# Two families of one-hot tiles in a graph kernel's frame loop, made by one comparison each against numbers kept in PSUM

## The chip, the cores and the metric

The kernel runs on one core of one Trainium2 chip. The metric is the device time of one execution in microseconds. A core has TensorE (PE in the profile, its weight loads PEld), VectorE (DVE), ScalarE (ACT), GpSimd (POOL) and SyncE (SP); each runs its own instruction stream in order, and they meet at semaphores. SBUF is the working memory of 128 partitions, PSUM the memory that TensorE writes, eight banks of 512 numbers per partition here.

## The reference, cut to what matters

A graph of 3125 nodes with 64 features and 103,125 edges, sorted by their row (`dst`), passes four layers, each with a residual and a layer norm.

```
L0: msg = sum_r (x[src] * (type == r)) @ W0[r]; out = segment_sum(msg, dst)
L1: agg = segment_sum(x[src], dst) / max(deg, 1); out = [agg, x] @ W.T + b
L2: out = segment_sum(x[src] * weight, dst)
L3: five products of the same weighted sum in a chain, differences, one dense layer, PReLU
x = layernorm(x + layer(x)) after each of them
```

Layer 0 needs, for every edge, the row of x @ W0[type] that belongs to its source and type. The later layers are products with the same sparse matrix (counts for L1, weights for L2 and L3), which the kernel builds once, as dense tiles in HBM.

## The kernel before, in words

Edges are worked in tiles of 128, one edge on each partition. Four tiles make a frame (G = 4); there are 202 frames. For each frame the kernel does two jobs.

The sums job (`frame_sums`) builds a piece of the dense matrices. A source is split in two: its number inside a chunk of 125 nodes, and a key that names the row relative to the frame's first row, and the chunk. VectorE makes a one-hot of the source number for each of four tiles, `sel_f` (line 1010, 128 numbers per partition), and a one-hot of the key, `key_b` (line 1014, 175, 225, 250 and 275 numbers wide, bf16). ScalarE scales the keys by the edge weights (`key_w`, line 741) and copies the source one-hots to bf16 (line 745). TensorE multiplies them (line 1417) into two PSUM banks, one for weights and one for counts. Then VectorE adds the first row of the frame to what is staged already (`first_node`, lines 989 and 990), ScalarE copies the rest out (lines 734 and 735), and SyncE stores each finished block of 125 rows to HBM (line 527). Two sets of buffers alternate, so VectorE makes the one-hots of frame f before it collects the sums of frame f - 1.

The rows job (`frame_rows`) adds up layer 0. GpSimd gathers 128 rows of 256 bytes for each tile with an indirect DMA (line 646), into a ring that holds two blocks of 28 tiles. VectorE makes a one-hot of each edge's row inside its block, `dsel` (line 1022, four instructions of 128 numbers), and TensorE multiplies it with the gathered rows (line 1427). After seven frames the block's sums are turned into place (lines 996 to 1005 and 1401).

The order is written out by hand. A loop of 12 trips handles 16 frames each: in every eight frames of sums, seven carry a frame of rows behind them. Ten more frames follow in straight code, seven of them with rows, so 175 frames of rows (700 tiles) lie in this part. On VectorE a frame is: wait for TensorE to have done with the buffer, `sel_f` x4, `key_b` x4, `first_node` of the frame before, `dsel` x4. The last 106 tiles of rows are done after it, between TensorE's work for layer 1 (line 1508). All one-hots compare `iota_f`, a tile in SBUF that holds 0 to 511 on each partition, with one number per partition; a comparison with a tile's numbers is one `tensor_scalar`, so four tiles take four.

Before layer 1 can end, every block must be stored and read back (line 558); layers 2 and 3 stream the stored matrices from HBM (lines 562 and 1584).

Of the kernel before, what the change touches and what calls it, by code (L numbers as in the profile page):

```python
# [7 lines left out]
ALU = mybir.AluOpType  # L8
# [3 lines left out]
P = 128  # L12
# [19 lines left out]
G = 4  # L32
# [10 lines left out]
KF = 7  # L43
# [11 lines left out]
ROWS = 2 * KF * LOOPS  # L55
# [59 lines left out]
def build(nc, x_in, src_in, dst_in, type_in, weight_in, rel_w, l1_w, l1_b, fc_w, fc_b, prelu_a, out):  # L115
    with ExitStack() as ctx:
# [3 lines left out]
        def sem(name):  # L120
            return ctx.enter_context(nc.semaphore(name))
# [69 lines left out]
        dsel = body.take([P, 2, G, P])  # L191
        e_stage = body.take([P, 2, ST, 3])
        d_stage = body.take([P, 2, NT])
        iota_f = body.take([P, 512])
# [34 lines left out]
        sel_f = body.take([P, 2, G, P])  # L229
# [61 lines left out]
        ps = ctx.enter_context(nc.psum_tensor("ps", [P, 8, 512], F32))  # L291
# [40 lines left out]
        self_ready = sem("self_ready")  # L332
# [9 lines left out]
        dsel_ready = sem("dsel_ready")  # L342
        rel_done = sem("rel_done")
# [5 lines left out]
        spread_step = sem("spread_step")  # L349
        ones_set = sem("ones_set")  # L350
        flag_ready = sem("flag_ready")
        x_tables = sem("x_tables")
        x_step = sem("x_step")
        x_reset = sem("x_reset")
# [481 lines left out]
        def _(v):  # L836
# [142 lines left out]
            v.sem_inc(rel_out, 1)  # L979
            v.sem_inc(acc_added, 1)  # L980

            def first_node(f, b, q, q2, need):

                v.wait_ge(blk_free, need)
                v.sem_inc(dve_passed, 1)
                v.wait_ge(win_done, f + 3)
                v.wait_ge(evicted, f + 2)
                a = stage[:, :, :, bass.ds(q, 1)].rearrange("p m c o -> p m (c o)")
                v.tensor_tensor(a, a, ps[:, 2 * b:2 * b + 2, 0:CH], ALU.add)  # L989
                v.tensor_copy(stage[:, 1, :, bass.ds(q2 + 1, FW - 1)],  # L990
                              ps[:, 2 * b + 1, 0:FC].rearrange("p (d c) -> p c d", c=CH)[:, :, 1:FW]).then_inc(added, 1)
# [14 lines left out]

            def frame_sums(f, b, half, s0):
                v.wait_ge(win_done, f + 1)
                for s in range(G):
                    last = v.tensor_scalar(sel_f[:, b, s, :], iota_f[:, 0:P], e_stage[:, half, s0 + s, 0:1], None, ALU.is_equal)  # L1010
                last.then_inc(self_ready, 1)
                q, q2, need = frame_values(v, f)
                for s in range(G):
                    last = v.tensor_scalar(key_b[:, b, KO[s]:KO[s] + KW[s]], iota_f[:, CH * SUB[s][0]:CH * SUB[s][1]],  # L1014
                                           e_stage[:, half, s0 + s, 1:2], None, ALU.is_equal)
                last.then_inc(key_ready, 1)
                first_node(f - 1, 1 - b, q, q2, need)

            def frame_rows(r, b, to, tiles=G):
                v.wait_ge(rel_done, r + 1)  # L1020
                for s in range(tiles):
                    last = v.tensor_scalar(dsel[:, b, s, :], iota_f[:, 0:P], to(s), None, ALU.is_equal)  # L1022
                last.then_inc(dsel_ready, 1)

            def staged_rows(half, k):
                return lambda s: d_stage[:, half, G * k + s:G * k + s + 1]

            with v.Fori(0, LOOPS) as it:
                for j in range(2 * SF):
                    half = j // SF  # L1030
                    if j % SF == 0:
                        v.wait_ge(staged, 2 * it + half + 1)
                    frame_sums(2 * SF * it + j, j % 2, half, G * (j % SF))
                    k = j % SF - 1
                    if k >= 0:
                        i = 2 * it + half
                        if k == 0:
                            v.wait_ge(rows_staged, i + 1)
                        if k == 3:
                            c0 = range_of(v, tab_c0, i, CH - 1)  # L1040
                        frame_rows(KF * i + k, (KF * half + k) % 2, staged_rows(half, k))
                        if k == 1:
                            block_out(i - 1, 1 - half, i)
                        if k == 3:
                            block_add(i - 1, c0)

            k = 0
            for j in range(NF - SUMS):
                if j % SF == 0:
                    v.wait_ge(staged, 2 * LOOPS + j // SF + 1)  # L1050
                frame_sums(SUMS + j, j % 2, j // SF, G * (j % SF))
                for _ in range(AHEAD[j]):
                    i = MID - 1
                    if k == 0:
                        v.wait_ge(rows_staged, i + 1)
                    if k == 3:
                        c0 = range_of(v, tab_c0, i, CH - 1)
                    frame_rows(ROWS + k, k % 2, staged_rows(0, k))
                    if k == 1:
                        block_out(i - 1, 1, i)  # L1060
                    if k == 3:
                        block_add(i - 1, c0)
                    k += 1
# [588 lines left out]
```

## Time and profile before

| what | before |
|---|---|
| median of three runs | 1577.0 us (1574.18 to 1580.14) |
| the profiled execution's own time | 1582.45 us |
| its span | 1580.7 us |
| PE, DVE, ACT, POOL busy over the span | 78%, 54%, 49%, 51% |
| granted TensorE clock, mean | 0.919 |
| gathers of GpSimd | 806, from 58.1 to 1092.7 us |
| frames of sums | 202, from about 66 to 973 us |

The table is to be read in time. Up to 58 us tables are loaded and layer 0's products are made; to about 973 us the frames run; to 1109 us layer 1 runs beside the last rows; from 1176 us on TensorE streams the matrices. VectorE, ScalarE and GpSimd have nearly all their work ahead of 1109 us, so a share of the whole span tells little of them.

### The profile page before, as it was taken

The page shows a single profiled execution, that of the slowest core. Times are in us where ns is not written, and L with a number is a line of the kernel's source. Part 1 is how long each engine was busy: PE and PEld are TensorE (multiplying, and loading weights), DVE is VectorE, ACT ScalarE, POOL GpSimd, SP SyncE. Part 2 cuts the span into 40 slices and gives each one's busy share as a digit, 9 for nine tenths or more (in the row PEclk, how much of TensorE's full clock was granted, in tenths as well). Part 3 has the DMA queues.
Part 4 walks back from the last instruction along what each step waited for, and adds up shares of the span by engine and source line. Part 5 has one row for each costly group of instructions (what it writes and reads, how often), then busy time and mean ns, then how long its engine had stood idle before and what let it go on. Part 6 is the DMA issues. An engine that isn't in the chain of part 4 may idle for free.

```text
span 1580.7 us, 27702 instructions
## 1 busy us (share of the span) xinstructions
PE 1237.7 (78%) x7894; PEld 901.9 (57%) x7895; DVE 857.3 (54%) x3149; ACT 782.0 (49%) x1594; POOL 802.4 (51%) x842
## 2 busy tenths in 40 slices
PE   6577777677777777776777776599669999999995
PEld 3366566566666666665666665355425555555445
DVE  3797877777887877777687877122400200000115
ACT  4497877868786878777687876000000000000011
POOL 3477777777777777777777777775000000000000
PEclk9799998989988999999899988599879999999998
DMA  9338878777787978777777788899899898898960
GB/s 278 147 60 124 125 107 124 108 108 108 108 128 106 134 115 128 114 111 107 109 105 108 117 119 125 215 369 363 353 421 374 321 352 346 313 389 285 405 236 21
DMA packets 235725, 307.64 MB, mean 195 GB/s; under 512 B 189213, under 2 KB 192561, under 8 KB 235553
## 3 DMA queue, kind: packets, MB, share of 16 engines
q1 hardware_dynamic: 206473, 278.38, 68.3%
q0 software_dynamic: 26176, 26.63, 9.8%
q10 hardware_dynamic: 2904, 0.94, 0.4%
q14 instruction: 136, 1.11, 0.2%
q8 instruction: 36, 0.59, 0.1%
HBM read 211.95 MB, written 93.91 MB: 193 GB/s over the span
## 4 chain that ended last, share of the span: by engine, by line
POOL 35%; PE 34%; issue 12%; DMA 11%; DVE 3%; SPq 2%; ACT 1%; ACTq 1%; DVEq 0%; POOLq 0%
POOL body L646 35%; PE ps L1584 20%; PE ps L1508 5%; DMA body<-rel_rows,body 5%; DMA body<-weights_t 4%; PE ps L1427 3%; PE ps L1417 2%; PE ps L1315 1%; SPq L527 1%; DMA counts_t_last<-body 1%; PE ps L1536 1%; SPq L562 1%; DMA body<-type 1%; PE ps L1613 1%; ACT body L741 1%
## 5 line engine op out<-in xcount | busy, mean ns | idle before, releaser
L646 POOL DMA_INDIRECT body<-rel_rows,body x806 | 790.2, 980 | 245.9 <-issue 242.9
L1417 PE MATMUL ps<-body 128*128 128x175 f32 (+5 forms) x2418 | 502.3, 363 | 175.6 <-ACT body L741 161.1
L1417 PEld LDWEIGHTS ps<-body 128*128 128x128 f32 (+1 forms) x2418 | 387.8, 176 | 256.8 <-issue 204.8
L741 ACT ACTIVATE body<-body 128x175 f32<-128x175 bf16 (+3 forms) x808 | 327.6, 477 | 143.8 <-DVE body L1014 134.7
L1584 PE MATMUL ps<-body 128*64 128x375 f32 (+1 forms) x2250 | 356.8, 463 | 26.1 <-DMA body<-weights_t 25.1
L1584 PEld LDWEIGHTS ps<-body 128*64 128x64 f32 x2250 | 188.6, 136 | 185.8 <-issue 113.0
L1427 PE MATMUL ps<-body 128*128 128x65 f32 x1612 | 221.1, 283 | 71.1 <-DMA body<-rel_rows,body 64.6
L1427 PEld LDWEIGHTS ps<-body 128*128 128x128 f32 x1612 | 209.2, 202 | 97.1 <-issue 69.1
L1014 DVE TENSOR_SCALAR body<-body 128x175 bf16<-128x175 f32 (+3 forms) x808 | 234.3, 351 | 0.2 <-issue 0.2
L734 ACT COPY body<-ps 128x950 f32 x203 | 197.7, 974 | 66.5 <-DVE body L990 65.4
L1022 DVE TENSOR_SCALAR body<-body 128x128 f32<-128x128 f32 x806 | 180.8, 300 | 82.4 <-PE ps L1427 80.4
L1010 DVE TENSOR_SCALAR body<-body 128x128 f32<-128x128 f32 x808 | 183.4, 302 | 23.2 <-issue 19.9
L772 ACT COPY y_t<-ps 128x375 f32<-128x375 f32 (+1 forms) x45 | 20.2, 450 | 316.8 <-PE ps L1584 316.8
L989 DVE TENSOR_TENSOR body<-body,ps 128x50 f32 x203 | 49.7, 245 | 166.3 <-PE ps L1417 163.2
L990 DVE COPY body<-ps 128x475 f32 x203 | 131.8, 649 | 0.1
L745 ACT CAST body<-body 128x512 bf16<-128x512 f32 x202 | 121.8, 603 | 0.0
L1259 DVE COPY body<-ps 128x1024 f32<-128x1024 f32 (+1 forms) x6 | 5.9, 991 | 211.7 <-PE ps L1536 211.7
L735 ACT COPY body<-ps 128x475 f32 x203 | 114.0, 561 | 0.0
L1508 PE MATMUL ps<-body 128*64 128x375 f32 (+1 forms) x450 | 84.5, 488 | 0.2 <-issue 0.2
L1508 PEld LDWEIGHTS ps<-body 128*64 128x64 f32 x450 | 35.4, 142 | 35.3 <-issue 30.3
L801 ACT COPY y_t<-ps 128x375 f32<-128x375 f32 (+1 forms) x9 | 4.0, 450 | 93.9 <-PE ps L1508 93.9
L1252 DVE TENSOR_TENSOR x<-ps,body 128x1024 f32<-128x1024 f32 (+1 forms) x2 | 2.0, 991 | 82.9 <-PE ps L1536 82.9
(189 smaller groups left out, 432.3 us busy)
## 6 DMA issues: line engine op xcount, KB each, us to landing
body<-weights_t SPq DMA_DIRECT2D x140, 937.5 KB, 7.7
weights_t<-body SPq DMA_DIRECT2D x120, 312.5 KB
counts_t<-body SPq DMA_DIRECT2D x120, 312.5 KB
body<-counts_t SPq DMA_DIRECT2D x40, 937.5 KB, 9.2
body<-rel_rows,body POOLq DMA_INDIRECT x806, 5.8
rel_rows<-body SPq DMA_DIRECT2D x12, 1024.0 KB, 5.9
body<-weights_t_last SPq DMA_DIRECT2D x25, 312.5 KB, 2.8
weights_t_last<-body SPq DMA_DIRECT2D x5, 312.5 KB
```

What stands on the lines that cost most here:

```text
L646: pool.indirect_dma_start(out=gathered[:, b % 2, G * k + s, 0:F], out_offset=None, in_=y_dram[:, :], in_offset=bass.IndirectOffsetOnAxis(a ...
L734: act.copy(stage[:, :, :, bass.ds(q + 1, FW - 1)], frame)
L741: last = act.activation(key_w[:, b, KO[s]:KO[s] + KW[s]], key_b[:, b, KO[s]:KO[s] + KW[s]], ACT.Copy, scale=e_stage[:, half, s0 + s, 2:3])
L745: act.copy(sel_b[:, b, :, :], sel_f[:, b, :, :]).then_inc(sel_ready, 1)
L990: v.tensor_copy(stage[:, 1, :, bass.ds(q2 + 1, FW - 1)], ps[:, 2 * b + 1, 0:FC].rearrange("p (d c) -> p c d", c=CH)[:, :, 1:FW]).then_inc( ...
L1010: last = v.tensor_scalar(sel_f[:, b, s, :], iota_f[:, 0:P], e_stage[:, half, s0 + s, 0:1], None, ALU.is_equal)
L1014: last = v.tensor_scalar(key_b[:, b, KO[s]:KO[s] + KW[s]], iota_f[:, CH * SUB[s][0]:CH * SUB[s][1]], e_stage[:, half, s0 + s, 1:2], None, ...
L1022: last = v.tensor_scalar(dsel[:, b, s, :], iota_f[:, 0:P], to(s), None, ALU.is_equal)
L1417: last = pe.matmul(ps[:, 2 * b + m, CH * SUB[s][0]:CH * SUB[s][1]], sel[:, b, s, :], key[:, b, KO[s]:KO[s] + KW[s]], start=(s == 0), stop= ...
L1427: last = pe.matmul(ps[:, 6 + half, 0:D1], dsel[:, b, s, :], gathered[:, half, G * k + s, :], start=(k == 0 and s == 0), stop=(last_one and ...
L1508: last = pe.matmul(o, x1[:, c, :], m[:, :, ci, :], start=(c < ends[0] + 2), stop=(c >= ends[1] - 2))
L1584: last = pe.matmul(o, x[:, c, :], m[:, :, ci, :], start=(c < 2), stop=(c >= CH - 2))
```

## The change

The numbers 0 to 511 are copied once from `iota_f` to PSUM bank 5, ahead of the loop. In `frame_sums` the four comparisons that make `sel_f` become one `tensor_tensor` of 4 x 128 numbers: its first input is the numbers in PSUM, repeated for each tile, its second the four sources of a partition in SBUF, each repeated 128 times. The four that make `dsel` in the loop and in the ten frames behind it become one in the same way, in a new function `loop_rows`. The key comparisons stay as they are, four `tensor_scalar` from SBUF; the last 106 tiles of rows stay in `frame_rows` as they are, as do the two comparisons that turn a block.

```diff
+        numbers_put = sem("numbers_put")
...
+            v.tensor_copy(ps[:, 5, :], iota_f[:, :]).then_inc(numbers_put, 1)
+            v.wait_ge(numbers_put, 1)
+
+            def numbers(tiles):
+                return ps[:, 5, 0:P].unsqueeze(1).to_broadcast([P, tiles, P])
...
             def frame_sums(f, b, half, s0):
                 v.wait_ge(win_done, f + 1)
-                for s in range(G):
-                    last = v.tensor_scalar(sel_f[:, b, s, :], iota_f[:, 0:P], e_stage[:, half, s0 + s, 0:1], None, ALU.is_equal)
-                last.then_inc(self_ready, 1)
+                v.tensor_tensor(sel_f[:, b, :, :], numbers(G), e_stage[:, half, s0:s0 + G, 0:1].to_broadcast([P, G, P]), ALU.is_equal).then_inc(self_ready, 1)
...
-            def staged_rows(half, k):
-                return lambda s: d_stage[:, half, G * k + s:G * k + s + 1]
+            def loop_rows(r, b, half, k):
+                v.wait_ge(rel_done, r + 1)
+                v.tensor_tensor(dsel[:, b, :, :], numbers(G), d_stage[:, half, G * k:G * k + G].unsqueeze(2).to_broadcast([P, G, P]), ALU.is_equal).then_inc(dsel_ready, 1)
...
-                        frame_rows(KF * i + k, (KF * half + k) % 2, staged_rows(half, k))
+                        loop_rows(KF * i + k, (KF * half + k) % 2, half, k)
...
-                    frame_rows(ROWS + k, k % 2, staged_rows(0, k))
+                    loop_rows(ROWS + k, k % 2, 0, k)
```

On VectorE, the first frame of the loop that has rows stands like this before (lines 1022 make `dsel`, 1010 `sel_f`, 1014 `key_b`, 989 and 990 are `first_node`; ISA and REGISTER_ALU rows are the sequencer's):

```order
L1022 TENSOR_SCALAR body<-body 128x128 [waits rel_done]
L1022 TENSOR_SCALAR body<-body 128x128 x3
L1010 TENSOR_SCALAR body<-body 128x128 [waits win_done]
L1010 TENSOR_SCALAR body<-body 128x128 x3
L482 ISA
L482 TENSOR_LOAD body
L482 ISA x2
L1014 TENSOR_SCALAR body<-body 128x175
L1014 TENSOR_SCALAR body<-body 128x225
L1014 TENSOR_SCALAR body<-body 128x250
L1014 TENSOR_SCALAR body<-body 128x275
```

and like this in the changed kernel (line 1033 makes `dsel`, 1017 `sel_f`, 1020 `key_b`):

```order
L1033 TENSOR_TENSOR body<-ps,body 128x512 [waits rel_done]
L1017 TENSOR_TENSOR body<-ps,body 128x512 [waits win_done]
L483 ISA
L483 TENSOR_LOAD body
L483 ISA x2
L1020 TENSOR_SCALAR body<-body 128x175
L1020 TENSOR_SCALAR body<-body 128x225
L1020 TENSOR_SCALAR body<-body 128x250
L1020 TENSOR_SCALAR body<-body 128x275
```

Eight instructions ahead of the keys have become two; what they wait for and the keys behind them are the same. Ahead of the loop, VectorE's last instruction was a memset (line 975 before, 976 after) and one copy now follows it:

```order
L973 TENSOR_SCALAR tab_flag<-body 1x1
L976 MEMSET body 128x50
L984 COPY ps<-body 128x512
L1035 UNCONDITIONAL_BRANCH
L1035 ISA
L1016 ISA
L1017 TENSOR_TENSOR body<-ps,body 128x512
```

The other engines' instructions stand in the same order as before.

## Rows read from the trace of the kernel before

**Rows 1.** Windows by stage: busy us (count) per engine, granted clock, DMA share, GB/s.
```profile
66.00:923.00 857.00, 632.32 (x3703) 542.43 (x3704) 675.16 (x2675) 667.08 (x1382) 653.83 (x667) 0.92 0.75 112
923.00:973.00 50.00, 38.09 (x217) 32.50 (x216) 37.13 (x148) 40.29 (x82) 38.11 (x40) 0.90 0.72 109
973.00:1006.00 33.00, 6.24 (x28) 5.24 (x28) 11.46 (x30) 4.55 (x7) 25.38 (x26) 0.55 0.86 124
1006.00:1109.00 103.00, 101.66 (x621) 61.74 (x622) 27.08 (x109) 6.71 (x14) 66.59 (x70) 0.91 0.93 351
```

**Rows 2.** Line 646 by itself: ns min/median/max of one gather, first and last start.
```profile
L646 POOL DMA_INDIRECT body<-rel_rows,body x806: 940/945/2068, 58.1 to 1092.7; - x162
```

**Rows 3.** Waits from 66 to 923 us: total us, times, longest us.
```profile
POOL body L646 <- issue: 200.6, 658, 0.3
PE ps L1427 <- DMA body<-rel_rows,body: 64.6, 41, 4.1
```

**Rows 4.** Chain of waits, 875 to 930 us, then 923 to 976 us by line.
```profile
911.53 10.58 DMA body<-rel_rows,body
...
by line: PE ps L1417 32.7%; issue 11.5%; ACT body L741 10.5%; DVE body L1014 8.1%; DVE body L1010 7.1%; DVE body L990 5.4%; PE ps L1427 5.3%; DVE body L1022 4.8%; DVE body L989 2.6%; ACT body L735 2.2%; DVEq L482 2.0%; DVEq L989 1.6%; SPq L
```

**Rows 5.** Groups by line: count, busy us, mean ns, idle time before them.
```profile
L1014 DVE TENSOR_SCALAR body<-body 128x175 bf16<-128x175 f32 (+3 forms) x808 | 234.3, 351 | 0.2 <-issue 0.2
L1010 DVE TENSOR_SCALAR body<-body 128x128 f32<-128x128 f32 x808 | 183.4, 302 | 23.2 <-issue 19.9 <-PE ps L1417 2.6 <-DVE body L975 0.7
L1022 DVE TENSOR_SCALAR body<-body 128x128 f32<-128x128 f32 x806 | 180.8, 300 | 82.4 <-PE ps L1427 80.4 <-issue 2.0
```

**Rows 6.** Longest shapes of a tensor_tensor that reads PSUM, by shape.
```profile
L1241 DVE TENSOR_TENSOR x<-ps,rdeg 128x1024 f32<-128x1024 f32 x1 | 1.2, 1224 | 1.4 <-PE ps L1536 1.4
...
L1210 DVE TENSOR_TENSOR y_t<-y_t,ps 128x375 f32<-128x375 f32 x8 | 4.4, 545 | 14.1 <-PE ps L1508 14.1
```

**Rows 7.** Timeline, 300 to 307 us, GpSimd and VectorE: start us, duration us.
```profile
300.09 0.87 DVE L1022 TENSOR_SCALAR body<-body 128x128 f32<-128x128 f32 x4 [0.19 <-PE ps L1427]
...
300.23 0.96 POOL L646 DMA_INDIRECT body<-rel_rows,body  x1 [0.30 <-issue]
...
301.50 1.56 POOL L646 DMA_INDIRECT body<-rel_rows,body  x1 [0.30 <-issue]
301.86 1.08 DVE L1014 TENSOR_SCALAR body<-body 128x175 bf16<-128x175 f32 x4
...
303.37 0.94 POOL L646 DMA_INDIRECT body<-rel_rows,body  x1 [0.30 <-issue]
303.58 0.87 DVE L1022 TENSOR_SCALAR body<-body 128x128 f32<-128x128 f32 x4
304.37 0.87 DVE L1010 TENSOR_SCALAR body<-body 128x128 f32<-128x128 f32 x4
...
304.62 1.74 POOL L646 DMA_INDIRECT body<-rel_rows,body  x1 [0.30 <-issue]
...
305.15 1.09 DVE L1014 TENSOR_SCALAR body<-body 128x175 bf16<-128x175 f32 x4
```

**Rows 8.** Windows of line 646 alone: GpSimd's busy us and count, in and behind the frames.
```profile
58.00:973.00 915.00, 698.20 (x712) 0.91 0.74 111
973.00:1094.00 121.00, 91.97 (x95) 0.80 0.92 295
```

**Rows 9.** Timeline, 955 to 1025 us, the two gathers of over 1.4 us.
```profile
980.39 1.56 POOL L646 DMA_INDIRECT body<-rel_rows,body  x1 [0.30 <-issue]
...
1020.22 2.07 POOL L646 DMA_INDIRECT body<-rel_rows,body  x1 [0.30 <-issue]
```

**Rows 10.** Timeline, 84 to 87 us: a key train beside an undisturbed gather.
```profile
85.14 1.34 DVE L1014 TENSOR_SCALAR body<-body 128x175 bf16<-128x175 f32 x4
85.41 0.95 POOL L646 DMA_INDIRECT body<-rel_rows,body  x1 [0.30 <-issue]
```

**Rows 11.** Line 1427 by itself: ns min/median/max of one matmul, first and last start.
```profile
L1427 PE MATMUL ps<-body x1612: 217/275/477, 76.7 to 1107.8; 128*128 128x65 f32 x180
```

## The prediction

> **What bounds the kernel now.** I read the busy times by stage first [rows 1]. From 66 to 923 us no engine is full: VectorE is busy 675 of 857 us, ScalarE 667, GpSimd 654, TensorE 632. GpSimd's figure hides that it never rests. Its waits in that stretch are 658 pauses of 0.3 us each, "issue" [rows 3], so a gather costs 0.945 us in the median and 0.30 us behind it, 1.25 us in all. From the first start at 58.1 us to the last at 1092.7 us it starts 806 gathers [rows 2], 1034.6 / 805 = 1.285 us apart. Eight frames of sums carry 28 gathers, 28 x 1.285 = 36.0 us, or 4.5 us a frame. VectorE works only 675 / 857 = 79% of that. The consumer's side agrees: TensorE's rows matmuls waited 64.6 us for gathered rows, 41 times [rows 3]. The chain of waits ends its last gather-bound piece with a landing from 911.53 us of 10.58 us [rows 4]. So until 922 us the frames run at the gathers' pace, not at VectorE's.
>
> From 923 to 973 us, the last ten frames carry seven frames of rows, and the chain runs through TensorE, VectorE and ScalarE: line 1417 32.7%, line 1014 8.1%, line 1010 7.1%, line 1022 4.8% [rows 4]. Here, and only here, the edited lines lie on the path. Then the last stores drain (973 to 1006 us, TensorE busy 6 us), and TensorE is full to 1109 us (101.66 of 103 us) [rows 1]. Everything behind that hangs on this and isn't touched.
>
> **The change, part by part.** *Work of VectorE.* Line 1010 costs 183.4 us for 202 frames, 0.908 us for four; line 1022 180.8 us for 806, of which 700 change, 157 us for 175 frames, 0.897 us for four [rows 5]. A tensor_tensor with its first input in PSUM took 545 ns for 375 numbers and 1224 ns for 1024 [rows 6]: 1.046 ns a number and 153 ns besides, so 512 numbers take 0.69 us. The 1224 ns one also repeats its SBUF input, as the new ones do. Saved: 202 x 0.22 = 44 us and 175 x 0.21 = 36 us, 80 us of VectorE's busy time. Bounds on one instruction: 0.55 us, the 375-number row, and 1.22 us, the 1024-number row; at the latter VectorE would need 0.3 us more in each of 377 places, 0.6 us a frame, where 4.5 - 675 / 857 x 4.5 = 0.95 us is free. I take 0.69 us.
>
> *What of it is on the path.* To 922 us, none: a quicker VectorE waits longer for rows. From 923 to 976 us lines 1010 and 1022 have 11.9% of 53 us of chain, 6.3 us, and shrink by 0.22 / 0.90: 1.5 us. Bounds 0 (the last rows arrive no sooner) and 3 us (the idle moments between them go too).
>
> *What of it meets GpSimd.* The pace of 1.285 us holds 805 x 0.035 = 28 us above 1.25. Where it comes from the timeline shows [rows 7]: the gather at 301.50 took 1.56 us and ended at 303.06, 0.12 us after the key train that began at 301.86 had ended (302.94); the one at 304.62 took 1.74 us and ended at 306.36, again 0.12 us behind the keys' end (306.24). The gather at 300.23 has row one-hots under it and took 0.96 us; the one at 303.37 likewise, 0.94 us. So it's the key train, which stays, that holds a gather up, and the short comparisons of 128 numbers hardly do. The stretch behind the frames weighs them by themselves: there 106 of line 1022's remain and no keys; 95 gathers took 91.97 us [rows 8], and without the two long ones [rows 9], (91.97 - 3.63) / 93 = 0.950 us, 0.005 above the median. Such comparisons cover (183.4 + 157) / 915 = 37% of the time in the frames and 106 x 0.30 / 121 = 26% there; scaled, 712 x 0.007 = 5 us is the most I read from it; since moments of other causes are in it, I take 2.5 us. The keys' part is then 712 x 0.036 - 2.5, some 23 us, and stays. For the two families the bounds are 0 and 28 us.
>
> The Trainium skill ("SBUF — State Buffer", Who interferes with whom) says that a `tensor_scalar` in a two-port mode takes the port pair that it shares with GpSimd for the whole instruction and that the other fully blocks, while an instruction with at most one SBUF input outside those modes doesn't contend. Rows 7 agree for the keys and show nearly nothing of it for the one-hots of 128 numbers. By that rule applied alike to every comparison, the one-hots would hold their share by busy time of the 28 us, which is the second case below; by the rows 2.5 us.
>
> *Setup.* One copy of 512 numbers and a wait, at most the 1.2 us of the 1024-number row, ahead of the first frame. Gathers begin at 58.1 us, the first rows matmul at 76.7 us [rows 11], and the 64.6 us of waiting for rows come behind it: they hide it. Without that cover it costs 1 us. The new waits are those that the old instructions had.
>
> **Sum.** 1582.45 - 2.5 - 1.5 = 1578.5 us for the profiled execution, 0.25% less. The median of the runs is 5.5 us below that execution, so I predict 1573 us. From no change this kernel's measurement tells about 0.5%, 7.9 us.
>
> **The rivals.**
> *A, forecast:* GpSimd's pace all but stays, 1573 us. For it: rows 3 and rows 7 to 9.
> *B, all comparisons hold GpSimd alike.* Then the removed ones (183.4 + 157 = 340 us, against the keys' 234 [rows 5]) take 59% of 28 us with them, 17 us, and 1.5 us at the end: 1558 us. For it: they hold VectorE longer than the keys do. Against: the 0.950 us.
> *C, the key trains meet fewer gathers.* Whether a train catches a gather depends on where it falls: at 85.14 us keys ran beside a gather that took 0.95 us, and were themselves drawn out to 1.34 us [rows 10] against 1.08. The trains move 0.2 to 0.4 us ahead of the gathers' beat. If half of the 23 us goes: 1577 - 11.5 - 4 = 1561 us.
> *D, they meet more: slower.* The same mechanism at the same place. A caught gather costs 1.56 - 0.945 = 0.6 or 0.8 us [rows 7], say 0.5 us on average with the shorter ones, so 23 us are some 46 of 202 trains. From some 70 trains on, 12 us more, the kernel is slower beyond the bound; with every second train caught, 101 x 0.5 = 50 us, it would be 1577 + 27 - 4 = 1600 us. Between these I put it at 1590 us. A VectorE that waits at fixed points of the gathers' beat could lock onto the bad place.
> *E, nothing moves:* landings, not starts, time the rows (10.58 us [rows 4]) and the tail is set by them, 1577 us.
>
> **How the numbers follow.** A 0.52, B 0.14, C 0.17, D 0.12, E 0.05. Faster by over 0.5% is B and C, 0.31; within it A and E, 0.57; slower D, 0.12. The range holds A with its spread, B, C and the lower half of D: 1557 to 1587 us.
>
> **What the changed profile would show.** Line 1017 x202 and line 1033 x175 at about 690 ns, VectorE's busy time down by 80 us; at over 1.0 us the first step is wrong. TensorE's wait for rows would grow from 64.6 us by some tens. Line 646's mean goes from 980 to about 977 ns; under 960 it is B or C, over 990 D; B if the long gathers beside keys remain and the many small delays are gone, C if the long ones are fewer. The frames would end at about 969 us in place of 973, with the stretches behind as long as now. A forecast that fails on the time with line 646 unchanged would mean that something other than GpSimd paces the frames.

## The result, and the profile after

The changed kernel took 1554.12 us in the median of four runs (1553.01 to 1556.54), the one before 1577.37 us on the same chip (1574.18 to 1580.14): ratio 0.9837, 95% interval 0.9811 to 0.9863. The forecast was 1573 us and its range ended at 1557 us. The kernel is faster by 23 us, where the forecast had 4 us, rival C 16 us and rival B 19 us.

| what | before | after |
|---|---|---|
| profiled execution's own time, its span | 1582.45, 1580.7 us | 1554.94, 1553.1 us |
| busy PE, DVE, ACT, POOL | 78%, 54%, 49%, 51% | 79%, 51%, 50%, 50% |
| granted TensorE clock, mean | 0.919 | 0.922 |
| gathers start | 58.1 to 1092.7 us | 57.9 to 1068.4 us |
| frames end at about | 973 us | 945 us |

The groups by line of the changed kernel answer to [rows 5], (columns: busy us, mean ns of one, idle time before them):

```profile
L1020 DVE TENSOR_SCALAR body<-body 128x175 bf16<-128x175 f32 (+3 forms) x808 | 245.1, 364 | 0.6 <-issue 0.6
L1017 DVE TENSOR_TENSOR body<-ps,body 128x512 f32<-128x512 f32 x202 | 137.2, 679 | 0.3 <-DVE ps L984 0.3
...
L1033 DVE TENSOR_TENSOR body<-ps,body 128x512 f32<-128x512 f32 x175 | 119.1, 680 | 6.3 <-PE ps L1434 4.6
```

Its gathers by themselves answer to [rows 2] (ns min/median/max, first and last start):

```profile
L647 POOL DMA_INDIRECT body<-rel_rows,body x806: 940/944/2167, 57.9 to 1068.4; - x162
```

The edited instructions cost what was forecast, 0.68 us. Two numbers are not as forecast. The gathers' median is still 0.94 us, but they are done 24.3 us sooner (1092.7 - 1068.4), which is most of the profiled execution's 27.5 us. Their spacing is (1068.4 - 57.9) / 805 = 1.255 us in place of 1.285. The pauses between gathers sum to 245 us in both traces, so only the gathers' own length changed. And the keys, whose code is the same, cost 245.1 us in place of 234.3 us.

The stages answer to [rows 1] (columns as there):

```profile
66.00:895.00 829.00, 621.32 (x3684) 535.34 (x3684) 612.04 (x1592) 660.85 (x1371) 627.25 (x663) 0.92 0.77 113
895.00:945.00 50.00, 38.21 (x234) 32.61 (x234) 39.18 (x102) 44.96 (x93) 37.81 (x41) 0.97 0.89 130
945.00:980.00 35.00, 7.67 (x35) 6.46 (x36) 11.36 (x30) 5.80 (x9) 26.77 (x28) 0.55 0.88 124
980.00:1082.00 102.00, 100.75 (x619) 60.54 (x617) 27.55 (x110) 5.45 (x12) 68.08 (x71) 0.92 0.94 355
```

The frames are 28 us shorter; from their end to the end of the span it is 608 us in both kernels (1580.7 - 973, 1553.1 - 945), so nothing behind them gave or took, as far as windows read to a few us tell. The waits of 66 to 895 us answer to [rows 3]:

```profile
DVE body L997 <- PE ps L1424: 204.8, 140, 8.3
POOL body L647 <- issue: 195.7, 642, 0.3
PE ps L1434 <- DMA body<-rel_rows,body: 54.5, 31, 6.1
```

TensorE waits less for rows than before, 54.5 us against 64.6, as they come sooner. GpSimd still has its 0.3 us pauses and hardly any other.

The same moments as in [rows 7], from the timeline of the changed kernel (start us, duration us), show where the time came from:

```profile
301.05 0.94 POOL L647 DMA_INDIRECT body<-rel_rows,body  x1 [0.30 <-issue]
301.35 1.28 DVE L1020 TENSOR_SCALAR body<-body 128x175 bf16<-128x175 f32 x4
...
304.79 0.94 POOL L647 DMA_INDIRECT body<-rel_rows,body  x1 [0.30 <-issue]
304.85 1.26 DVE L1020 TENSOR_SCALAR body<-body 128x175 bf16<-128x175 f32 x4
```

In rows 7 the four keys lay across a gather twice and took 1.08 us, and the gathers 1.56 and 1.74 us. Here they lie across a gather twice again; the gathers take 0.94 us and the keys 1.28 and 1.26 us. When they meet, GpSimd now goes first, and VectorE, which has room, pays 0.2 us.

All 806 gathers of each trace give four counts. Excess is the sum of their lengths less 0.945 us each. A long gather took over 1.2 us. A meeting is lost by GpSimd when a long gather has a key comparison beside it; it is lost by VectorE when a key that starts inside a gather takes over 80 ns more than the median of its width. No meeting of any trace is both.

- Before: excess 28.5 us, 40 long gathers, of which 36 have keys beside them. 105 meetings; VectorE lost 69, GpSimd 36.
- After: excess 4.5 us, 3 long gathers, none beside keys. 126 meetings; VectorE lost all of them.

So the two engines meet no less often than before; what changed is who is held. A key that VectorE loses takes 0.17 us more in the mean. In every kernel of this document 2 to 4 long gathers have no key near them, so these are not the keys' work.

Is it only where in a gather the keys start? The same traces say no. Of the keys that start 0.48 to 0.62 us after a gather, 114 of 115 are drawn out in the changed kernel and none lies in a long gather; before, 54 of 101 are drawn out and 15 lie in long gathers. Nine of these 15 have, in the changed kernel's two traces (the second is f5_after_again, below), counterparts of the same width with a start within 5 ns, 26 in all, and each counterpart was drawn out, beside a gather that wasn't long.

### The profile page after: what moved, and what is told of

It reads as the page before. It is cut to its first block, busy times and chain, and to the rows that moved or that the text cites. A ratio compares the mean times of both kernels' runs of the same rounds, so it can differ in the third digit from the quotient of the medians.

```text
span 1553.1 us, 26572 instructions
## 1 busy us (share of the span) xinstructions
PE 1225.3 (79%) x7894; PEld 893.3 (58%) x7895; DVE 796.6 (51%) x2019; ACT 780.4 (50%) x1594; POOL 778.4 (50%) x842
## 4 chain that ended last, share of the span: by engine, by line
PE 38%; POOL 25%; DMA 12%; issue 12%; DVE 5%; ACT 3%; SPq 3%; ACTq 1%; DVEq 1%; POOLq 0%
POOL body L647 25%; PE ps L1591 21%; DMA body<-rel_rows,body 6%; PE ps L1515 5%; PE ps L1424 4%; DMA body<-weights_t 3%; PE ps L1434 3%; ACT body L742 2%; DVE body L1020 2%; SPq L528 2%; PE ps L1322 1%; DMA counts_t_last<-body 1%; DMA counts_t<-body 1%; PE ps L1543 1%; SPq L563 1%
## 5 line engine op out<-in xcount | busy, mean ns | idle before, releaser
L647 POOL DMA_INDIRECT body<-rel_rows,body x806 | 766.2, 951 | 245.9 <-issue 238.0
L1424 PE MATMUL ps<-body 128*128 128x175 f32 (+5 forms) x2418 | 489.7, 357 | 166.4 <-ACT body L742 154.9
L1424 PEld LDWEIGHTS ps<-body 128*128 128x128 f32 (+1 forms) x2418 | 378.8, 172 | 244.4 <-issue 193.1
L1020 DVE TENSOR_SCALAR body<-body 128x175 bf16<-128x175 f32 (+3 forms) x808 | 245.1, 364 | 0.6 <-issue 0.6
L1017 DVE TENSOR_TENSOR body<-ps,body 128x512 f32<-128x512 f32 x202 | 137.2, 679 | 0.3 <-DVE ps L984 0.3
L1033 DVE TENSOR_TENSOR body<-ps,body 128x512 f32<-128x512 f32 x175 | 119.1, 680 | 6.3 <-PE ps L1434 4.6
L1028 DVE TENSOR_SCALAR body<-body 128x128 f32<-128x128 f32 x106 | 24.0, 308 | 76.3 <-PE ps L1434 75.2
```

The costliest lines, as they stand in the source:

```text
L647: pool.indirect_dma_start(out=gathered[:, b % 2, G * k + s, 0:F], out_offset=None, in_=y_dram[:, :], in_offset=bass.IndirectOffsetOnAxis(a ...
L1017: v.tensor_tensor(sel_f[:, b, :, :], numbers(G), e_stage[:, half, s0:s0 + G, 0:1].to_broadcast([P, G, P]), ALU.is_equal).then_inc(self_rea ...
L1033: v.tensor_tensor(dsel[:, b, :, :], numbers(G), d_stage[:, half, G * k:G * k + G].unsqueeze(2).to_broadcast([P, G, P]), ALU.is_equal).then ...
L1424: last = pe.matmul(ps[:, 2 * b + m, CH * SUB[s][0]:CH * SUB[s][1]], sel[:, b, s, :], key[:, b, KO[s]:KO[s] + KW[s]], start=(s == 0), stop= ...
```

## The experiments

Sets of runs fell on different chips, on which the kernel before took 1577 to 1618 us, so ratios stand within a set. On the slower ones (sets 2 and 3) transfers took longer: from 66 to 960 us the DMA engines were busy 82% in e8 and 86% in e13 for 108 and 109 GB/s, against 75% for 112 GB/s in the kernel before. Times there measure more than gathers: e6, e7 and e8 took 33, 25 and 61 us more than the tops of their ranges. The tallies of gathers can still be compared. The expectations name their theories by letters; their two-port comparisons are the `tensor_scalar` that read the numbers in SBUF. V: the gain is VectorE's own speed. S, B and H: every two-port comparison holds GpSimd by its busy time (rival B). P, and C in the prediction: the keys meet fewer gathers. C in f5: the gain depends on the chip. Q: a VectorE without rest holds GpSimd. T: only an unbroken train of two-port comparisons can hold a gather to its end. N: the number of short instructions of any kind ahead of the keys decides; N': only their length in time. R: the number of `tensor_scalar` in a run ahead of the meeting decides. O: the kind of the instruction right ahead decides. M: the number of VectorE's instructions in a frame decides, unless one of another kind stands right ahead.

All tallies in one table. "Instructions" are VectorE's in a frame with rows: rows, sources, what is added, four keys, two of `first_node`. TS is `tensor_scalar`, TT `tensor_tensor`. "Won, lost" are GpSimd's meetings with keys.

| kernel | ahead of the keys | instructions | mean ns | excess us | long | won, lost |
|---|---|---|---|---|---|---|
| before | rows 4 TS, sources 4 TS, SBUF | 14 | 980 | 28.5 | 40 | 69, 36 |
| the same again | | 14 | 979 | 27.5 | 37 | 77, 33 |
| e3_psum_singly | the same eight from PSUM | 14 | 981 | 29.1 | 38 | 47, 36 |
| e1_sources_only | rows 4 TS, sources TT | 11 | 954 | 7.0 | 8 | 84, 4 |
| e2_rows_only | rows TT, sources 4 TS | 11 | 962 | 13.7 | 18 | 50, 14 |
| e12_sources_singly | rows TT, sources 4 TS, PSUM | 11 | 961 | 13.2 | 19 | 80, 17 |
| after | TT, TT | 8 | 951 | 4.5 | 3 | 126, 0 |
| the same again | | 8 | 950 | 4.2 | 4 | 115, 0 |
| e8_sources_pad | TT, TT, reduce | 9 | 949 | 2.9 | 3 | 97, 0 |
| e13_tiny_scalar | TT, TT, tiny TS | 9 | 951 | 5.1 | 6 | 75, 3 |
| e9_both_pad | TT, reduce, TT, reduce | 10 | 954 | 6.9 | 6 | 109, 3 |
| f1_tiny_scalars | TT, TT, 4 tiny TS | 12 | 962 | 13.4 | 16 | 84, 12 |
| g1_eight_tiny_scalars | TT, TT, 8 tiny TS | 16 | 1004 | 47.4 | 68 | 45, 65 |
| e14_scalar_break | before + tiny TS | 15 | 1002 | 45.5 | 62 | 73, 58 |
| f2_break_before_sources | rows, tiny copy, sources | 15 | 1019 | 59.5 | 86 | 60, 82 |
| e4_break_before_keys | before + tiny copy | 15 | 965 | 15.8 | 8 | 51, 5 |
| f3_break_in_keys | before, tiny copy behind 2nd key | 15 | 959 | 11.3 | 7 | 102, 3 |
| e10_tiny_copies | TT, TT, 4 tiny copies | 12 | 949 | 3.3 | 2 | 94, 0 |

### Set 1: the families apart, from PSUM singly, and a break

e1_sources_only is the changed kernel with the rows' comparisons back as four from SBUF; e2_rows_only has the sources' back instead:

```diff
-                v.tensor_tensor(dsel[:, b, :, :], numbers(G), ...)
+                for s in range(G):
+                    last = v.tensor_scalar(dsel[:, b, s, :], iota_f[:, 0:P], ...)
```

> The changed kernel with the row one-hots of the loop back to four tensor_scalar from SBUF; only the source one-hots are one tensor_tensor from PSUM. What stands right ahead of the keys then holds no port. Theory T (train): keys hold GpSimd up only where two-port comparisons run into them without a break; so the gathers' mean is near the changed kernel's, 951 to 958 ns, and the time 1552 to 1560 us. Theory S (shares, case B of the prediction): every comparison holds GpSimd by its busy time; mean about 965 to 972 ns, time 1562 to 1570 us. Theory P (place, case C): it is a matter of where the keys fall in the gathers' beat; anything from 950 to 980 ns, with the long gathers bunched at other places. Theory V (VectorE's own speed gives the gain): half of it, 1564 to 1567 us, whatever the gathers take.

> The changed kernel with the source one-hots back to four tensor_scalar from SBUF; only the row one-hots of the loop are one tensor_tensor from PSUM. The keys again stand right behind four two-port comparisons. T: gathers' mean stays high, 970 to 982 ns, time 1568 to 1578 us. S: mean 965 to 972 ns, time 1560 to 1570 us. P: anything. V: 1566 to 1569 us.

Against the kernel before at 1579.54 us: e1 1560.26 us, 0.9877 [0.9848, 0.9907]; e2 1565.06 us, 0.9911 [0.9881, 0.9942]. Each family alone gives most of the gain. The gathers of e1 and then of e2:

```profile
L647 POOL DMA_INDIRECT body<-rel_rows,body x806 | 768.7, 954 | 245.9 <-issue 239.5 <-PE ps L1436 6.4
```

```profile
L647 POOL DMA_INDIRECT body<-rel_rows,body x806 | 775.3, 962 | 245.9 <-issue 239.5 <-PE ps L1436 6.4
```

The excess falls by 21.5 us in e1 and by 14.8 us in e2, 36 together, where both give 24: it isn't a share by busy time, and both means lie below what S expected. e2's is below T's range too. GpSimd loses 4 of 88 meetings in e1 and 14 of 64 in e2.

e3_psum_singly makes both families as four `tensor_scalar` each that read the numbers in PSUM, so they have one SBUF tensor less, but their number stays:

```diff
-                    last = v.tensor_scalar(sel_f[:, b, s, :], iota_f[:, 0:P], ...)
+                    last = v.tensor_scalar(sel_f[:, b, s, :], ps[:, 5, 0:P], ...)
```

> Both families read the numbers in PSUM, but one tile at a time: eight tensor_scalar as before the change, each with its input in PSUM, so that VectorE is not quicker than before (some 0.9 to 1.2 us for four). T and S: no two-port comparison is left but the keys, so the gathers' mean is 950 to 956 ns and the time 1552 to 1562 us. V: no gain, 1573 to 1590 us. P: cannot be told from T by the mean alone.

It took 1604.74 us, 1.0149 [1.0092, 1.0207], slower than before, with VectorE busy 930 us in place of 857. The gathers and the new sources (line 1018):

```profile
L647 POOL DMA_INDIRECT body<-rel_rows,body x806 | 790.8, 981 | 248.4 <-issue 241.3 <-PE ps L1438 7.1
...
L1018 DVE TENSOR_SCALAR body<-ps,body 128x128 f32<-128x128 f32 x808 | 225.5, 340 | 28.1 <-issue 14.8 <-PE ps L1428 12.9 <-DVE ps L984 0.3
```

Not one of the eight reads the numbers from SBUF any more, and the gathers are held as before: 38 long. This takes S away, and T: the short comparisons' own use of SBUF isn't what the change removed.

e4_break_before_keys is the kernel before with one copy of one number from PSUM ahead of the keys:

```diff
+                v.tensor_copy(scratch[:, b:b + 1], ps[:, 5, 0:1])
                 for s in range(G):   # the keys
```

> The kernel before (sources and rows as tensor_scalar from SBUF), with one copy of a single number per partition from PSUM put between the source one-hots and the keys, 0.1 to 0.2 us of VectorE more per frame. T: the train is broken ahead of the keys, so most of the long gathers go: mean 952 to 962 ns, time 1554 to 1566 us. S: nothing changes, 975 to 982 ns, 1575 to 1582 us. V: slower by nothing to 5 us. P: a shift of the keys by 0.1 to 0.2 us changes the mean somewhat either way.

1567.80 us, 0.993 [0.9904, 0.9955]. VectorE has 31.7 us of copies more, and the kernel is faster. Time and mean lie just above T's ranges, 8 long gathers are left of 40:

```profile
L648 POOL DMA_INDIRECT body<-rel_rows,body x806 | 777.5, 965 | 245.9 <-issue 241.3 <-PE ps L1440 4.6
...
L1022 DVE COPY scratch<-ps 128x1 f32<-128x1 f32 x202 | 31.7, 157 | 0.2 <-issue 0.2
```

### Set 2: a VectorE as slow as before, and the keys from PSUM

e8_sources_pad is the changed kernel with a reduce of the 512 numbers in PSUM behind the sources, 0.68 us of work; e9_both_pad has another behind the rows:

```diff
+                v.tensor_reduce(scratch[:, b:b + 1], ps[:, 5, 0:512], axis=AX.X, op=ALU.add)
```

> The changed kernel with one more instruction per frame between the source one-hots and the keys: a sum over the 512 numbers in PSUM into one number of a spare tile, some 0.7 us of VectorE, no port shared with GpSimd. VectorE's work per frame is then that of the kernel before, in few long instructions. The earlier runs left two theories. Theory N (number): GpSimd loses the pair at the keys where many short instructions run into them; here there are two long ones, so the gathers stay at 950 to 956 ns and the time is 1553 to 1562 us. Theory Q (pace): GpSimd loses it where VectorE hardly rests; then the mean goes to 962 to 982 ns and the time to 1563 to 1582 us. Theory P (place): moved by 0.7 us the keys meet the gathers elsewhere; the long gathers would bunch.

> The same with such a sum behind the row one-hots too, so that VectorE is full, as with the single comparisons from PSUM (1605 us), but in four long instructions ahead of the keys instead of eight short ones. N: gathers 950 to 957 ns, though the time is 1600 us or more, VectorE bound. Q: gathers 970 to 985 ns. The time alone tells nothing here.

Before took 1598.89 us here; e8 1623.27 us, 1.0159 [1.012, 1.0199]; e9 1688.75 us, 1.0535 [1.0483, 1.0587]. The gathers of e8:

```profile
L648 POOL DMA_INDIRECT body<-rel_rows,body x806 | 764.6, 949 | 284.5 <-issue 238.6 <-PE ps L1436 45.9
...
L1019 DVE TENSOR_REDUCE scratch<-ps 128x1 f32<-128x512 f32 x202 | 137.3, 680 | 0.0
```

VectorE is busier than before the change, 901 us against 857, and the kernel is slower than before, but the gathers run freely at 949 ns; what grew is their wait for room in the ring, 45.9 us. e9, where VectorE is busy 1001 us, has a mean of 954 ns and 3 of 112 meetings lost. So V and Q are no cause of what the gathers do. That the 0.68 us ahead of the keys is what slows e8 is likely, not shown: both the work and its place ahead of the keys are new, and no run parts them.

e6_keys_only is the kernel before with the keys read from PSUM, e7_all_psum the changed kernel with the same:

```diff
-                    last = v.tensor_scalar(key_b[:, b, ...], iota_f[:, ...], ...)
+                    last = v.tensor_scalar(key_b[:, b, ...], ps[:, 5, ...], ...)
```

> The kernel before, with the keys alone compared from PSUM (four tensor_scalar of 175 to 275 numbers), sources and rows as tensor_scalar from SBUF. The keys take some 1.4 to 1.6 us instead of 1.1 us. If only keys hold GpSimd, all long gathers go: mean 948 to 955 ns; if the comparisons of 128 numbers can do it too when nothing else is there, 955 to 970 ns. VectorE's work per frame rises from 3.9 to 4.3 us, near the gathers' pace, so the time is 1560 to 1600 us.

> The changed kernel with the keys compared from PSUM as well, so that no comparison of the loop shares a port with GpSimd. Gathers 947 to 951 ns; VectorE's work per frame about 3.35 + 0.4 = 3.8 us, the keys' path to ScalarE 0.4 us longer. All theories: time 1550 to 1565 us; it says whether anything is left to gain at the keys.

e6: 1632.85 us, 1.0205 [1.0164, 1.0245], its keys 449 ns in place of 351, 3 long gathers, but 21 more of 1.055 to 1.2 us, mean 961 ns. e7: 1589.78 us, 0.9942 [0.9918, 0.9965], 2 long, mean 949 ns. The gathers and the keys (line 1022) of e6:

```profile
L647 POOL DMA_INDIRECT body<-rel_rows,body x806 | 774.4, 961 | 287.4 <-issue 240.2 <-PE ps L1438 47.2
...
L1022 DVE TENSOR_SCALAR body<-ps,body 128x175 bf16<-128x175 f32 (+3 forms) x808 | 312.8, 449 | 0.3 <-issue 0.3
```

With no key in SBUF the long gathers beside keys go: all 3 and 2 that are left have none near them. The short comparisons from SBUF then hold gathers a little and often, 12.8 us of excess against 3.2 us in e7, some 10 us for them. So the long ones need the keys.

### Set 3: what stands right ahead of the keys

e10_tiny_copies is the changed kernel with four copies of one number ahead of the keys; e13_tiny_scalar has one `tensor_scalar` of one number from PSUM there, and e14_scalar_break is the kernel before with that one. e12_sources_singly is the changed kernel with its sources as four `tensor_scalar` from PSUM.

```diff
+                v.tensor_scalar(scratch[:, b:b + 1], ps[:, 5, 0:1], e_stage[:, half, s0, 0:1], None, ALU.is_equal)
```

> The changed kernel with four copies of one number per partition from PSUM put between the source one-hots and the keys, some 0.3 us of VectorE per frame. So far long gathers (over 1.2 us) numbered 40 before, 3 after, 8 with sources changed alone, 18 with rows changed alone, 38 with eight single comparisons from PSUM ahead of the keys, 8 with one tiny copy there, 3 and 6 with a sum from PSUM there. Theory N (number): GpSimd loses the pair where many short instructions run into the keys; here four do, so 15 or more long gathers, mean 965 ns or more. Theory O (kind): it loses where the instruction right ahead of the keys is another tensor_scalar, wherever that reads; here it is a copy, so under 10 long gathers, mean under 957 ns. Time by O 1% or so above the changed kernel, by N 2%.

> The changed kernel with the source one-hots as four tensor_scalar that read PSUM; rows stay one tensor_tensor. Against the run with sources as four tensor_scalar from SBUF (18 long gathers, mean 962 ns) it takes the port away and leaves number and kind. N and O: about the same, 12 to 25 long gathers, mean 958 to 970 ns. Theory H (holding): the port that comparisons of 128 numbers hold is what starts it; then under 8 long ones and a mean under 956 ns.

> The changed kernel with one tensor_scalar of one number per partition from PSUM put right ahead of the keys, some 0.07 to 0.16 us. O: the instruction ahead of the keys is a tensor_scalar again, so the long gathers return, 12 or more, mean 958 ns or more, time 1% above the changed kernel. N: one short instruction is few, under 8 long ones, mean under 956 ns, time within 0.5% of it.

> The kernel before with the same tiny tensor_scalar from PSUM between source one-hots and keys, in the place where the tiny copy brought the long gathers from 40 to 8 and the mean from 980 to 965 ns. O: the same kind on both sides, so nothing is broken, 25 or more long gathers, mean 972 ns or more. If a break by any instruction without a port does it (theory T, train, in its weaker form): 5 to 14 long ones, mean 960 to 968 ns, like the copy.

Before took 1617.92 us here; e10 0.9991 [0.997, 1.0012], e12 1.0012 [0.9993, 1.0032], e13 0.9964 [0.994, 0.9987], e14 1.0043 [1.0018, 1.0068]. The four times say little. e10 and e13 hold hardly a gather and still gain only 0.1% and 0.4%, so on this chip freed gathers bought little; the changed kernel itself wasn't run there. The tallies do say something: one tiny `tensor_scalar` ahead of the keys leaves the changed kernel at 6 long gathers and takes the kernel before from 40 to 62; one tiny copy takes the kernel before to 8, and four leave the changed kernel at 2. O falls with e13, N with e10 (15 or more were expected of four short copies). e12 with 19 is close to e2 with 18, so H falls: four singles make losses, whether they read SBUF or not. The gathers of e14:

```profile
L648 POOL DMA_INDIRECT body<-rel_rows,body x806 | 807.2, 1002 | 245.9 <-issue 242.6 <-PE ps L1440 3.3
```

### Set 4: both kernels again, and two runs that part R from M

f5_after_again and f4_before_again are the two kernels unchanged, f1_tiny_scalars the changed one with four of the tiny `tensor_scalar`, f2_break_before_sources the kernel before with the tiny copy between rows and sources, so that the run of `tensor_scalar` up to the keys is four long.

> The changed kernel again, on whatever chip this is: the kernel before took 1577 us where the prediction was tested and 1580, 1599 and 1618 us in the later sets. Theory C (chip): the gain needs the gathers to be the bound, so where the kernel before takes 1577 to 1582 us the ratio is 0.983 to 0.987, and where its stores are slower and it takes 1600 us or more the ratio is 0.993 to 1.000. Gathers over 1.2 us: 2 to 5, wherever it runs.

> The kernel before again, for its trace: how far the count of long gathers varies by itself. Theory R (run), which the counts so far suggest: GpSimd loses the pair at the keys where an unbroken run of tensor_scalar instructions, whether they read SBUF or PSUM, leads into them. Long gathers by length of the run: 0: 2, 3, 3, 6, 8, 8; 1: 6; 4: 18, 19; 8: 38, 40; 9: 62. Here the run is 8: 33 to 50 long gathers, mean 976 to 988 ns.

> The changed kernel with four tensor_scalar of one number per partition from PSUM ahead of the keys, the twin of the run with four tiny copies there (2 long gathers, mean 949 ns). R: a run of four leads into the keys, so 12 to 25 long gathers, mean 957 to 970 ns. Theory N' (length in time): such tiny ones take 0.3 us together and hold no port, so 2 to 8 long gathers, mean under 954 ns, like the copies.

> The kernel before with one tiny copy from PSUM between row and source one-hots, so that the run into the keys is four instead of eight. R: 12 to 25 long gathers instead of some 40, mean 958 to 970 ns. If the break must stand right ahead of the keys to matter: 33 or more, mean 976 ns or more. If any break in a frame is as good as another: 4 to 11, mean under 966 ns, as with the copy right ahead of the keys (8).

Before took 1586.44 us; f5 1555.38 us, 0.9822 [0.9771, 0.9874], f4 1578.93 us in its one run; f1 1572.38 us, 0.9908 [0.9876, 0.994]; f2 1609.66 us, 1.0158 [1.0085, 1.023]. f5's ratio is just under the 0.983 to 0.987 that it expected of a fast chip. The tallies of both kernels repeat (37 and 4 long). f2 has the most of all, 86 long, where R, by the runs of four in e2 and e12, wanted some 18. R falls. f1 with 16 long is in R's range all the same, and N', which wanted 2 to 8, falls by it. The gathers of f2:

```profile
L648 POOL DMA_INDIRECT body<-rel_rows,body x806 | 821.2, 1019 | 246.0 <-issue 241.4 <-PE ps L1440 4.6
```

### Set 5: M put to the test

f3_break_in_keys is the kernel before with the tiny copy between the second and third key; g1_eight_tiny_scalars the changed kernel with eight of the tiny `tensor_scalar` ahead of the keys.

> The kernel before with one tiny copy from PSUM in the middle of the four keys, behind the second. The run of four with a copy between rows and sources (86 long gathers) has felled theory R, length of the unbroken run. Theory M, what is left: GpSimd loses where many short instructions go ahead of the keys (it rises with their number in a frame), unless one of another kind stands right ahead of the comparison that it meets. Here the first two keys meet it as before and the last two behind a copy: gathers over 1.2 us between 10 and 30, and the longest kinds (over 1.5 us, held to the keys' end) mostly gone. If the copy only works ahead of all four keys, or only its place in the frame counts: 33 or more long gathers, mean 976 ns or more.

> The changed kernel with eight tensor_scalar of one number per partition from PSUM ahead of the keys; four of them gave 16 long gathers, four copies 2, none 3 and 4. M: more of them lose more often, 25 or more long gathers, mean 968 ns or more. If only the kind of the one right ahead counts and the number does not: 10 to 20 again, mean 958 to 966 ns.

Before took 1580.41 us; f3 1567.75 us, 0.9918 [0.9893, 0.9943]; g1 1638.18 us, 1.0355 [1.0217, 1.0493]. f3's 7 long gathers are even fewer than M's 10 to 30; g1's 68 are in M's range. g1 has 18.9 us more excess than the kernel before, with the change in place; the rest of its 58 us isn't split, and VectorE is busy 968 us there (gathers, and the added ones on line 1021):

```profile
L648 POOL DMA_INDIRECT body<-rel_rows,body x806 | 809.0, 1004 | 253.0 <-issue 239.2 <-PE ps L1437 13.7
...
L1021 DVE TENSOR_SCALAR scratch<-ps,body 128x1 f32<-128x1 f32 x1616 | 219.4, 205 | 1.3 <-issue 0.4
```

and its timeline shows the gather at 311.78 undisturbed and two later ones held by keys:

```profile
311.78 0.94 POOL L648 DMA_INDIRECT body<-rel_rows,body  x1 [0.30 <-issue]
...
314.23 1.08 DVE L1023 TENSOR_SCALAR body<-body 128x175 bf16<-128x175 f32 x4
314.27 1.85 POOL L648 DMA_INDIRECT body<-rel_rows,body  x1 [0.30 <-issue]
...
317.68 1.66 POOL L648 DMA_INDIRECT body<-rel_rows,body  x1 [0.30 <-issue]
318.14 1.07 DVE L1023 TENSOR_SCALAR body<-body 128x175 bf16<-128x175 f32 x4
```

The gather at 317.68 ends at 319.34, 0.13 us behind the keys' end (319.21), as in [rows 7]: it was caught late in its course. The one at 314.27 was caught right at its start; the keys end at 315.31 and it still has 0.81 us to do, to 316.12. Of the long gathers beside keys in g1, 39 end in the first way and 26 in the second; before, 31 and 5.

In f3 no gather is over 1.5 us, where before has 17, and the three that have keys beside them took 1.21, 1.21 and 1.40 us, as if the break lets a blocked gather in after half the train. Its gathers by themselves (the maximum, 1428 ns, has no key near it):

```profile
L648 POOL DMA_INDIRECT body<-rel_rows,body x806: 940/944/1428, 58.0 to 1075.4; - x162
```

**What is shown and what is open.** Shown: the gain is the gathers' excess. In the sets on the faster chips e1, e2, e4 and f3 are faster than before by 19.3, 14.5, 11.7 and 12.7 us and have 21.5, 14.8, 12.7 and 17.2 us less excess, though VectorE is busy 863 us in e4 and 871 us in f3, more than before. e3 and g1, where VectorE is busy 930 and 968 us, are slower by more than their excess.

Shown, by e3, e12, f1 and g1: how often a gather loses to the keys depends on how many short `tensor_scalar` VectorE has ahead of them, and not on whether those read SBUF. With 0, 1, 4 and 8 tiny ones in the changed kernel GpSimd loses 0 of 126, 3 of 78, 12 of 96 and 65 of 110 meetings. Over all rows, by the column of instructions: 8 to 10, at most 4% lost; 11 and 12, 5 to 22%; 14 to 16, 30 to 59%. Shown, by e4, e10 and f3, which stand outside this order: with a copy right ahead of the keys or between them GpSimd loses at most 9%, and 2 to 8 gathers are long.

M was made after f2, as a summary of the rows up to then; only f3 and g1 came after it, and f3 has fewer long gathers than it expected. Why it is so is open. Nothing in the trace shows how the winner is picked. All the added runs were of `tensor_scalar`, copies and reduces. Where in a gather a key starts can't be the whole of it, by the equal starts with unequal outcomes above, but it could have a part, above all in f2.

## Why the prediction was wrong, by its own steps

- *Work of VectorE*: right for one instruction, too high in the sum. 0.69 us was read from two rows of other `tensor_tensor` [rows 6]; 679 and 680 ns were measured. The sum of 80 us saved became 61 us in busy time (857.3 to 796.6). Four singles cover 0.87 us [rows 7] and not 0.90, so 377 x 0.19 = 72 us were to be saved, and the keys grew by 10.8 us.
- *What of it is on the path*: neither borne out nor refuted. Of the profiled executions' 27.5 us, 24.0 us is excess, which leaves 3.5 us, over the bound of 3; the repeated pair differs by 22.6 us with 23.3 us of excess, which leaves less than nothing. The 1.5 us can't be told from noise.
- *What of it meets GpSimd*: **this is the step that failed.** It took 2.5 us for the two families and said of the keys' 23 us that they stay. Nearly the whole of it went: the excess of the gathers fell from 28.5 to 4.5 us. The bound of 28 us in that step held; the value taken inside it didn't. The weighing behind the frames was no help: of the 0.46 us by which its 93 gathers exceed 0.945 us each, 0.40 us is one more long gather, at 984.76 us, that the limit of 1.4 us in [rows 9] left in. With the keys off SBUF (e6) the short ones hold some 10 us, not 2.5, but taken off SBUF beside the keys (e3) they give nothing back. I read rightly that the keys, and not the short comparisons, hold the long gathers. I then took it that a cause whose instructions aren't edited keeps its cost. The cost is of a meeting of two engines, and its outcome depended on what VectorE had done just ahead. [rows 10] showed this already: a key train beside a gather, where the gather took 0.95 us and the train 1.34. I used it for rival C, as a question of place, when it showed a meeting with another winner; the same trace has 69 of that kind and 36 of the other.
- *Setup*: right, the gathers start at 57.9 us and VectorE's first 512 numbers wait 0.3 us for the copy.
- *Rivals*: B came nearest in size (1558 us), but its ground fell: its shares by busy time would give e3 a good part of the gain, and e3 had none. C expected the trains to meet fewer gathers; there are 126 meetings where there were 105, and GpSimd loses none. D's more losses do occur (g1, f2, e14), by other edits.
- *What the profile would show*: the mark "under 960 ns it is B or C" came (951 ns), and the one that parts them pointed to C, whose ground the meetings don't bear out. TensorE's wait for rows was to grow by tens and fell by 10 us. The frames end at 945 us, not 969.

The Trainium skill ("SBUF — State Buffer", Who interferes with whom) says that whoever issues first gets the shared pair for the whole instruction and the other is fully blocked. The trace agrees for a key that waits 0.2 us for a gather. For a gather that loses it shows more: it stays blocked over the train of four keys and ends 0.12 us behind it [rows 7], and in f3, with the train cut in two, those beside keys take no longer than 1.40 us. Who was first can't be read from the starts: keys with starts within 5 ns of each other had unequal outcomes.

The last check is by the sum. With 24.0 us of excess gone the profiled execution should take 1582.45 - 24.0 - 1.5 = 1557 us; it took 1554.94, 2 us less. GpSimd's spacing, 1.255 us, is within 0.01 us of the 1.25 that a gather takes by itself, so this source of time is all but used up. No experiment had a lower median than the changed kernel.

## What to carry to other kernels

Where GpSimd issues transfers beside VectorE's SBUF comparisons, look at each pair that overlaps and ask who was drawn out, not only whether they overlap: the same overlap costs 0.2 us on an engine with room or 0.6 to 0.8 us on the one that sets the pace. Then treat that cost as belonging to the pair and its surroundings: an edit that leaves the costly instructions as they are can still remove or double it, so its forecast needs the whole of the cost as a range. A stream of few, long instructions was the safe side here, and a one-number copy ahead of the train was a cheap test of it (0.993). On the slower chips of sets 2 and 3 the gathers of e7, e10 and e13 were free as well, and the gain was 0.6, 0.1 and 0.4%, so how much such a cost gives back depends on what else the frames wait for.

## What the runs showed of the hardware

- A gather and the keys get in each other's way at set places in the gather. In the changed kernel the keys that were drawn out started 0.47 to 0.66 us after a gather, before 64 of 69 did so and the others up to 0.73 us. Long gathers beside keys end 0.11 to 0.12 us behind the last key (31 of 36 before, 39 of 65 in g1) or 0.81 to 0.82 us behind it (5 and 26). This is read from the starts and ends of both in the traces.
- The loser pays unequally: VectorE 0.17 us in the mean (before), for one key; GpSimd until the train is over, 1.36 to 1.77 us before and 1.24 to 1.85 us in g1, in place of 0.945.
- `tensor_scalar` of 128 numbers reading PSUM took 340 ns against 302 from SBUF; keys 449 against 351. A single number copied from PSUM took 157 ns in the mean (e4). A `tensor_tensor` of 512 numbers with a PSUM input repeated four times and an SBUF input repeated 128 times took 680 ns, as much as a reduce of 512 from PSUM.
